# Clamp and scale of block maxima moved from the vector engine to GpSimd, in an attention block with an FP4-quantised feed-forward network

## Chip, cores and metric

One Trainium2 chip, a program on 8 cores. Each core works on one batch row; the weights are repeated on every core and the cores exchange nothing. The metric is the device time in microseconds of the slowest core.

## What is computed

Input `y` is (8, 2048, 256), all in float32. The reference, cut to what matters:

```python
q = (y @ Wq + bq) / sqrt(256); k = y @ Wk + bk; v = y @ Wv + bv
w = softmax(causal(q @ k.T)); x = layernorm(y + (w @ v) @ Wo + bo)

def fp4_quant_dequant(x):              # blocks of 16 along the last dim
    scale = maximum(max(abs(xb)) / 6.0, 1e-12)
    xn = xb / scale
    return GRID[searchsorted(MID, abs(xn))] * sign(xn) * scale

def fp4_linear(x, w): return fp4_quant_dequant(x) @ fp4_quant_dequant(w).T
h = silu(fp4_linear(x, w_gate)) * fp4_linear(x, w_up)      # 256 -> 704
out = layernorm(x + fp4_linear(h, w_down))                  # 704 -> 256
```

So three things are quantised in blocks of 16: the weights (once), `x` after the first layer norm (once for each tile of 128 rows) and `h` (once for each tile).

## The kernel before

The 2048 rows are 16 tiles of 128. All five engine queues run through the same slots, numbered s = 0 to 28, with the order in each slot written out by hand; engines keep in step through semaphores alone, and each queue is worked strictly in order. In slot s, tile s goes through scores and softmax and tile s-1 through the product with the values (PV) and the first layer norm. Tile s-9 has its gate and up products, tile s-10 its `h` quantised, tile s-11 its down product. Slots 0 to 15 have attention scores in them, slots 9 to 24 have a gate product; from slot 17 on a shorter order is used (`step_alone`).

A float32 product is made as three matmuls of a high and a low part. The high part is copied out of PSUM by ScalarE, and VectorE (DVE) subtracts it to give the low part; `rest_of_v`, `rest_of_x`, `rest_of_p`, `rest_of_h`, `rest_of_work` and `rest_of_w` are these subtractions (v_lo, xT_lo, pT_lo, hT_lo, yT_lo or qT_lo, wgu_lo or wd_lo). `rest_of_work` is for the projection of later tiles' queries and the turning of their inputs ("pair" and "piece"), done beside slots 0 to 11.

Quantising a part takes a chain: maximum of each block (DVE, `tensor_reduce`), clamp and scale (DVE, `tensor_scalar`), reciprocal (DVE), multiplication by it, absolute value (ScalarE), adding and taking away a large number so that it rounds, and multiplication by the scale. For the tiles of `x`, DVE makes the maxima, clamp and reciprocal at the end of slot s-1 (`x_maxima`, `x_inverse`), and GpSimd (POOL) multiplies early in slot s (`xv_divided`). `X_SLOT` gives the slot: one tile in slots 7 to 10, two in slots 11 to 15, one in slots 16 and 17.

The weights are quantised in three parts of 128 x 1408: FIRST before slot 0, SECOND (in slots 0 to 3) and DOWN (slots 3 to 7). `w_inverse` is two DVE clamps, one for the scale and one for the divisor, and a reciprocal. `w_added_magic`, `w_rounded_magic` and `w_scaled` are three POOL passes over all of a part. PE then turns the parts unit by unit: units 0 and 1 (FIRST) in slots 3 and 4, units 2 to 5 (SECOND) in slots 5, 6 and 7, units 6 to 9 (DOWN) in slots 8 and 9.

POOL in a slot, in this order: `hv_divided` of `h`, `xv_divided`, in odd slots `residual` (bias added to two tiles of input), `hv_added`, `hp_rounded`, `hq_scaled`, the weight passes of the slot, `xq_scaled`, and `root` (a power for the layer norms).

Of the kernel before, what the change touches and what calls it, by code (L numbers as in the profile page):

```python
# [18 lines left out]
ALU = mybir.AluOpType  # L19
# [4 lines left out]
P = 128  # L24
SEQ, H, INNER = 2048, 256, 704
# [8 lines left out]
BLOCK = 16  # L34
# [9 lines left out]
N_SLOTS = LEAD + LN2  # L44
# [26 lines left out]
UNIT_SLOT_END = max(UNITS_LAST) + 1  # L71


SECOND_MAX_SLOT, SECOND_INVERSE_SLOT, SECOND_DIVIDE_SLOT, SECOND_SIZE_SLOT, SECOND_ADD_SLOT, SECOND_SCALE_SLOT = 0, 0, 1, 1, 2, 3
DOWN_MAX_SLOT, DOWN_INVERSE_SLOT, DOWN_DIVIDE_SLOT, DOWN_SIZE_SLOT, DOWN_ADD_SLOT, DOWN_SCALE_SLOT = 3, 4, 4, 5, 6, 7


def groups(i):
# [7 lines left out]
def program(nc, y, Wq, bq, Wk, bk, Wv, bv, Wo, bo, wg, wu, wd, out):  # L86
    ctx = ExitStack()
    with ctx:
        def sb(name, shape, dt=F32):
            return ctx.enter_context(nc.sbuf_tensor(name, shape, dt))  # L90

        def sem(name):
            return ctx.enter_context(nc.semaphore(name))
# [42 lines left out]
        st1, st2 = sb("st1", [P, 6]), sb("st2", [P, 6])  # L136
        moments = sb("moments", [P, SLOTS, 2, 2])
        ve, rstd = sb("ve", [P, SLOTS, 2]), sb("rstd", [P, SLOTS, 2])
        xamax = sb("xamax", [P, H // BLOCK])
        xinv, xsize = (sb(n, [P, 4, H // BLOCK]) for n in ("xinv", "xsize"))  # L140
        hamax, hinv = (sb(n, [P, INNER // BLOCK]) for n in ("hamax", "hinv"))
        xscale, hscale = sb("xscale", [P, 2, H // BLOCK]), sb("hscale", [P, 2, INNER // BLOCK])
# [67 lines left out]
        hT_lo_set = sem("hT_lo_set")  # L210
        h_done = sem("h_done")
        ln1 = sem("ln1")
        x_scale = sem("x_scale")
        h_scale = sem("h_scale")
        h_magic = sem("h_magic")
        ln2 = sem("ln2")
# [79 lines left out]
        def x_at_slot(s):  # L296

            return [m for m in range(TILES) if X_SLOT[m] == s]
# [48 lines left out]
        def after(tile, each=1, more=None):  # L347

            return tile * each + (each if more is None else more)
# [15 lines left out]
        def wait(eng, semaphore, value):  # L365
            if value > 0:
                eng.wait_ge(semaphore, value)
# [51 lines left out]
            return (h_quant, 4 * tile + stage) if tile < LAST else (h_quant_end, stage)  # L419

        def xv_divided(eng, m):
            wait(eng, x_scale, after(m, 3))
            eng.tensor_tensor(blocks(xv[:, m % 2, :]), blocks(nx1[:, m % N_SLOTS, :]), spread(xinv[:, m % 4, :], H // BLOCK),
                              ALU.mult).then_inc(x_at(m, 0)[0], 1)

# [70 lines left out]
        def hq_scaled(eng, m, cols=slice(0, INNER)):  # L496
# [5 lines left out]
                              spread(hscale[:, m % 2, scales], (cols.stop - cols.start) // BLOCK),  # L502
                              ALU.mult).then_inc(h_at(m, 0)[0], 1)


        def w_divided(eng, n):
            eng.wait_ge(w_quant[n], W_INV)
# [78 lines left out]
        def _(pool):  # L586
# [31 lines left out]
            def weights(s):  # L618

                if s == -1:  # L620
                    w_added_magic(pool, FIRST)
                    w_rounded_magic(pool, FIRST)
                    w_scaled(pool, FIRST)
                elif s == SECOND_ADD_SLOT:
                    w_added_magic(pool, SECOND)
                    w_rounded_magic(pool, SECOND)
                elif s == SECOND_SCALE_SLOT:
                    w_scaled(pool, SECOND)
                elif s == DOWN_DIVIDE_SLOT:
                    w_divided(pool, DOWN)  # L630
                elif s == DOWN_ADD_SLOT:
                    w_added_magic(pool, DOWN)
                    w_rounded_magic(pool, DOWN)
                elif s == DOWN_SCALE_SLOT:
                    w_scaled(pool, DOWN)

            def first_roots():

# [9 lines left out]
            def step(s):  # L648
                m4, t = tile_at(s, H_QUANT), attention_at(s)
                if m4 == 0:  # L650
                    pool.wait_ge(turned_ffn, len(units))
                    pool.memset(hq[:, :, INNER:KD * P], 0.0).then_inc(consts_set, 1)
                if m4 is not None and m4 < LAST:
                    hv_divided(pool, m4)
                for m in x_at_slot(s):
                    xv_divided(pool, m)
                if s % 2 == 1 and s // 2 + 1 < PAIRS:
                    residual(s // 2 + 1)
                if s == EARLY + 1:
                    first_roots()  # L660
                if m4 is not None and m4 < LAST:
                    if not h_by_vector(m4):
                        hv_added(pool, m4)
                        hp_rounded(pool, m4)
                    hq_scaled(pool, m4)
                weights(s)
                for m in x_at_slot(s):
                    xq_scaled(pool, m)
                if EARLY < s <= LAST + LN2 + LEAD:
                    root(s)  # L670
# [215 lines left out]
        def _(dve):  # L886
# [5 lines left out]

            def w_inverse(n):

                sixth = -SIXTH / NUDGE
                dve.wait_ge(w_quant[n], W_MAX)
                dve.tensor_scalar(wscale[:, n, :], winv[:, n, :], sixth, 6e-12 * sixth,
                                  ALU.mult, ALU.min).then_inc(w_quant[n], 1)
                dve.wait_ge(w_quant[n], W_SCALE)
                dve.tensor_scalar(winv[:, n, :], winv[:, n, :], SIXTH * NUDGE, 1e-12 * NUDGE,  # L900
                                  ALU.mult, ALU.max).then_inc(w_quant[n], 1)
                dve.wait_ge(w_quant[n], W_DIV)
                dve.reciprocal(winv[:, n, :], winv[:, n, :]).then_inc(w_quant[n], 1)

# [5 lines left out]
            def rest_of_work(kind, which, bank=psC):  # L910
# [4 lines left out]
                else:  # L915
# [21 lines left out]
            dve.tensor_tensor(wvo_lo[:, :, H:H + 1], column, wvo_hi[:, :, H:H + 1].bitcast(F32),  # L937
                              ALU.subtract).then_inc(attn_w, 1)
            w_maxima(FIRST)
            w_inverse(FIRST)  # L940
            rest_of_work(*first_work[2])
            rest_of_work(*first_work[3], psB)
# [8 lines left out]
            def weights(s):  # L951

                if s == SECOND_MAX_SLOT:
                    w_maxima(SECOND)
                if s == SECOND_INVERSE_SLOT:
                    w_inverse(SECOND)
                if s == SECOND_DIVIDE_SLOT:
                    w_divided(dve, SECOND)
                if s == SECOND_ADD_SLOT:
                    w_magics(dve, SECOND)  # L960
                if s == DOWN_MAX_SLOT:
                    w_maxima(DOWN)
                if s == DOWN_INVERSE_SLOT:
                    w_inverse(DOWN)
                if s == DOWN_ADD_SLOT:
                    w_magics(dve, DOWN)
# [87 lines left out]

            def x_maxima(tile):
                wait(dve, nx1_set, after(tile))
                block_max(x_scale, nx1[:, tile % N_SLOTS, :], xamax[:, :])

            def x_inverse(tile):
                wait(dve, x_scale, after(tile, 3, 1))  # L1060
                wait(dve, xscale_set, after(tile - 4))
                if tile >= 4:
                    wait(dve, *x_at(tile - 4, 1))
                dve.tensor_scalar(xsize[:, tile % 4, :], xamax[:, :], SIXTH * NUDGE, 1e-12 * NUDGE,  # L1064
                                  ALU.mult, ALU.max).then_inc(x_scale, 1)
                wait(dve, x_scale, after(tile, 3, 2))
                dve.reciprocal(xinv[:, tile % 4, :], xsize[:, tile % 4, :]).then_inc(x_scale, 1)

            def maximum(t, prev, m4):

# [29 lines left out]
            def step(s):  # L1100
# [8 lines left out]
                if m6 is not None and t is None:  # L1109
                    residual2(m6)  # L1110
                rest_of_p(prev, 0)
                rest_of_p(prev, 1)
                if t is not None:
                    maximum(t, prev, m4)
# [38 lines left out]
                    rest_of_w(n)  # L1153
                for m in x_at_slot(s + 1):
                    x_maxima(m)
                    x_inverse(m)

            def step_alone(s):
                m3, m4, m5, m6 = (tile_at(s, lag) for lag in (GATE, H_QUANT, DOWN_AT, LN2))
                at_end = m4 == LAST or m5 == LAST  # L1160
                if m6 is not None and not at_end:
                    residual2(m6)
                if m5 is not None:
                    rest_of_h(m5, 0)
                    rest_of_h(m5, 1)
                m2 = tile_at(s + 1, GATE)
                if m2 is not None:
                    rest_of_x(m2)
                if m6 is not None and not at_end:
                    stats2(m6)  # L1170
                if m4 is not None:
                    h_added_by_vector(dve, m4)
                if m6 is not None and not at_end:
                    moments2(m6)
                if m4 is not None:
                    h_rounded_by_vector(dve, m4)
                for m in x_at_slot(s):
                    xv_rounded(dve, m)
                if m4 == LAST:
                    hq_scaled(dve, LAST, slice(0, h_cut(LAST)))  # L1180
                    hq_scaled(dve, LAST, slice(h_cut(LAST), INNER))
                if m6 is not None and at_end:
                    residual2(m6)
                    stats2(m6)
                    moments2(m6)
                if m3 is not None:
                    gated_product(m3)
                    h_maxima(m3)
                    h_inverse(m3)
                if m3 == LAST:  # L1190
                    hv_divided(dve, LAST)
# [380 lines left out]
```

## Time and profile before

| | us |
|---|---|
| three runs | 311.79, 311.93, 318.97; median 311.93 |
| the profiled execution's own time | 312.25 |
| span of its slowest core (core 4) | 310.5 |
| spans of the eight cores | 306.5 to 310.5 |
| granted clock of TensorE, mean of core 4 | 0.984 |

The profile is of core 4 in one execution. Its span runs from the first to the last instruction; some 1.8 us of the execution's time lie around it. PE is TensorE's matmuls, PEld its weight loads, ACT is ScalarE, SP issues the DMAs.

### The profile page before, as it was taken

To read this page: it belongs to the slowest core of one execution; us is meant where nothing else is said; L and a number is where in the kernel's file an instruction comes from. 1 tells how busy PE (TensorE), PEld (TensorE's weight loads), DVE (VectorE), ACT (ScalarE), POOL (GpSimd) and SP (SyncE) were. 2 spreads that over 40 slices of the span, in tenths; PEclk is the share of its full clock that TensorE was granted. 3 is DMA by queue.
4 is the path that set the end of the run, shared out by engine and by line. 5 is a ranking of instruction groups with operands and counts; after the bars stand their busy time and mean duration, and the time that the engine had idled before them with its cause. 6 is when DMAs were issued, how large, how long until landed. Compare 5 with 4: busy or idle time off the path is not lost.

```text
span 310.5 us, 5097 instructions; the slowest of 8 cores (306.5 to 310.5 us)
## 1 busy us (share of the span) xinstructions
PE 273.9 (88%) x1848; PEld 255.9 (82%) x1848; DVE 239.6 (77%) x517; ACT 161.9 (52%) x344; POOL 145.9 (47%) x136
## 2 busy tenths in 40 slices
PE   2598399998597999899999999999799889999963
PEld 1486298897596989689998998989799889999952
DVE  0257989978778686768969699696848989999893
ACT  2234174465436675647384682937534545555444
POOL 3002959608824046573546655345426445444512
PEclk9989989999979999999999999999999999999999
DMA  4870001101000000000000000000000000000001
GB/s 100 254 230 2 0 0 35 37 0 36 0 0 2 1 10 2 0 3 8 0 11 1 2 25 2 25 0 3 26 2 25 17 19 17 19 17 20 18 34 51
DMA packets 9194, 8.18 MB, mean 26 GB/s; under 512 B 1553, under 2 KB 8914, under 8 KB 9170
## 3 DMA queue, kind: packets, MB, share of 16 engines
q1 hardware_dynamic: 8352, 7.87, 8.2%
q8 instruction: 14, 0.23, 0.3%
q10 hardware_dynamic: 818, 0.00, 0.1%
q14 instruction: 10, 0.08, 0.1%
HBM read 5.31 MB, written 2.10 MB: 24 GB/s over the span
## 4 chain that ended last, share of the span: by engine, by line
PE 41%; DVE 40%; issue 6%; ACT 6%; DMA 3%; POOL 2%; SPq 0%; POOLq 0%; DVEq 0%; ACTq 0%
PE psS L1203 7%; PE psS L1207 6%; PE psS L1204 6%; PE psO L1207 4%; PE psO L1203 4%; PE psO L1204 4%; DVE xsize L1064 4%; DMA y_in<-in_L_attn_y_all 3%; DVE chunk_max L1085 3%; DVE pT_lo L973 3%; DVE hamax L994 3%; DVE ffn L1038 3%; ACT probs L818 2%; DVE hT L990 2%; PE psS L1219 2%
## 5 line engine op out<-in xcount | busy, mean ns | idle before, releaser
L1203 PE MATMUL psO<-v_hi,pT_hi 128*128 128x256 f32 x136 | 39.7, 292 | 1.9 <-DVE pT_lo L973 1.9
L818 ACT ACTIVATE probs<-psS,exp_bias 128x128 f32<-128x128 f32 (+15 forms) x16 | 18.7, 1169 | 39.7 <-DVE exp_bias L1097 39.7
L1207 PE MATMUL psO<-v_hi,pT_lo 128*128 128x256 f32 x136 | 38.6, 284 | 0.0
L1204 PE MATMUL psO<-v_lo,pT_hi 128*128 128x256 f32 x136 | 38.6, 284 | 0.0
L1203 PE MATMUL psS<-wgu_hi,xT_hi 128*128 128x352 f32 x96 | 31.9, 332 | 1.6 <-DVE xT_lo L984 1.6
L501 POOL TENSOR_TENSOR hq<-ffn,hscale 128x704 f32<-128x704 f32 x15 | 20.9, 1395 | 23.7 <-DVE ffn L483 22.8
L438 POOL TENSOR_TENSOR xq<-xq,xscale 128x256 f32<-128x256 f32 x16 | 10.2, 637 | 46.5 <-DVE xq L432 46.5
L1203 PE MATMUL psS<-yT_hi,qT_hi 128*128 128x512 f32 (+3 forms) x80 | 31.5, 394 | 0.4 <-DVE qT_lo L917 0.3
L1204 PE MATMUL psS<-wgu_lo,xT_hi 128*128 128x352 f32 x96 | 31.1, 324 | 0.0
L1207 PE MATMUL psS<-wgu_hi,xT_lo 128*128 128x352 f32 x96 | 31.0, 323 | 0.0
L1207 PE MATMUL psS<-yT_hi,qT_lo 128*128 128x512 f32 (+3 forms) x80 | 29.2, 365 | 0.0
L1204 PE MATMUL psS<-yT_lo,qT_hi 128*128 128x512 f32 (+3 forms) x80 | 29.2, 365 | 0.0
L1203 PEld LDWEIGHTS psO<-v_hi,pT_hi 128*128 128x128 f32 x136 | 26.0, 191 | 2.7 <-DVE pT_lo L973 2.4
L472 POOL TENSOR_TENSOR ffn<-ffn,hinv 128x704 f32<-128x704 f32 x15 | 20.9, 1391 | 14.9 <-DVE hinv L1053 14.9
L1204 PEld LDWEIGHTS psO<-v_lo,pT_hi 128*128 128x128 f32 x136 | 26.1, 192 | 0.2
L1207 PEld LDWEIGHTS psO<-v_hi,pT_lo 128*128 128x128 f32 x136 | 26.0, 191 | 0.0
L736 ACT ACTIVATE pT_hi<-psA 128x512 fp32r<-128x512 f32 (+3 forms) x24 | 13.3, 553 | 22.3 <-PE psA L1332 22.2
L1203 PE MATMUL psO<-wd_hi,hT 128*128 128x256 f32 x84 | 23.9, 284 | 1.1 <-DVE hT L990 1.1
L1207 PE MATMUL psO<-wd_hi,hT 128*128 128x256 f32 x84 | 23.7, 282 | 0.0
L1204 PE MATMUL psO<-wd_lo,hT 128*128 128x256 f32 x84 | 23.6, 281 | 0.0
L615 POOL TENSOR_TENSOR y_in<-y_in,vbias 128x512 f32<-128x512 f32 x8 | 11.7, 1459 | 24.6 <-DVE vbias L948 24.6
L1085 DVE TENSOR_REDUCE chunk_max<-psS 128x1 f32<-128x512 f32 (+2 forms) x36 | 21.8, 619 | 1.6 <-PE psS L1207 1.2
(216 smaller groups left out, 887.9 us busy)
## 6 DMA issues: line engine op xcount, KB each, us to landing
y_in<-in_L_attn_y_all SPq DMA_DIRECT2D x8, 256.0 KB, 8.0
out<-x SPq DMA_DIRECT2D x16, 128.0 KB, 1.7
hq<-in_L_ffn_w_down SPq DMA_DIRECT2D x1, 704.0 KB, 9.1
ffn<-in_L_ffn_w_gate SPq DMA_DIRECT2D x1, 640.0 KB, 8.3
ffn<-in_L_ffn_w_up SPq DMA_DIRECT2D x1, 640.0 KB, 9.1
hT_x<-hT SPq DMA_DIRECT2D x12, 32.0 KB, 1.8
probs<-in_L_attn_Wq SPq DMA_DIRECT2D x1, 256.0 KB, 3.0
probs<-in_L_attn_Wk SPq DMA_DIRECT2D x1, 256.0 KB, 5.2
```

Source lines behind the costliest of these rows:

```text
L438: eng.tensor_tensor(blocks(xq[:, m % X_SLOTS, :]), blocks(xq[:, m % X_SLOTS, :]), spread(xscale[:, m % 2, :], H // BLOCK), ALU.mult).then_ ...
L472: eng.tensor_tensor(blocks(hv), blocks(h), spread(hinv[:, :], INNER // BLOCK), ALU.mult).then_inc(h_at(m, 0)[0], 1)
L501: eng.tensor_tensor(blocks(hq[:, m % 2, cols]), blocks(hp[:, cols].bitcast(F32)), spread(hscale[:, m % 2, scales], (cols.stop - cols.start ...
L615: pool.tensor_tensor(y_pair(pair), y_pair(pair), vbias[:, :].unsqueeze(1).broadcast_to([P, 2, H]), ALU.add).then_inc(yb_set, 1)
L736: act.activation(pT_hi[:, slot, 0:w], psAB(g)[:, 0:w], ACT.Copy).then_inc(pT_hi_set, 1)
L818: act.activation(probs[:, t % 2, 0:(t + 1) * P], psS[:, moved(t):moved(t) + (t + 1) * P], ACT.Exp, bias=exp_bias[:, t % 2:t % 2 + 1], accu ...
L973: dve.tensor_tensor(pT_lo[:, slot, 0:w], psAB(g)[:, 0:w], pT_hi[:, slot, 0:w].bitcast(F32), ALU.subtract).then_inc(pT_lo_set, 1)
L1064: dve.tensor_scalar(xsize[:, tile % 4, :], xamax[:, :], SIXTH * NUDGE, 1e-12 * NUDGE, ALU.mult, ALU.max).then_inc(x_scale, 1)
L1085: dve.tensor_reduce(chunk_max[:, c:c + 1], psS[:, lo:hi], AX.X, ALU.max).then_inc(max_part, 1)
L1203: pe.matmul(dst, a_hi, b_hi, start=first, stop=False)
L1204: pe.matmul(dst, a_hi, b_lo, start=False, stop=False)
L1207: return pe.matmul(dst, a_lo, b_hi, start=False, stop=last)
```

## The change

Three things:

1. Tiles of `x`: DVE writes the block maxima straight into `xsize`. POOL clamps and scales them in place (`x_bounded`), after `hv_divided` and ahead of `xv_divided` of the same slot. DVE takes the reciprocal in slot s, between the first and the second `rest_of_p`, and not at the end of slot s-1. In `step_alone` it comes after `residual2`.
2. Weight parts SECOND and DOWN: the two clamps of each go from DVE to POOL (`w_bounds`), at the end of POOL's slot. FIRST keeps them on DVE.
3. Slots. SECOND: maxima 0 to 1, reciprocal 0 to 2, division 1 to 2, size 1 to 2, adding 2 to 3, scaling stays in 3. DOWN: maxima stay in 3, reciprocal and division in 4, size in 5, adding in 6; scaling goes from 7 to 6.

```diff
-SECOND_MAX_SLOT, SECOND_INVERSE_SLOT, SECOND_DIVIDE_SLOT, SECOND_SIZE_SLOT, SECOND_ADD_SLOT, SECOND_SCALE_SLOT = 0, 0, 1, 1, 2, 3
-DOWN_MAX_SLOT, DOWN_INVERSE_SLOT, DOWN_DIVIDE_SLOT, DOWN_SIZE_SLOT, DOWN_ADD_SLOT, DOWN_SCALE_SLOT = 3, 4, 4, 5, 6, 7
+SECOND_MAX_SLOT, SECOND_DIVIDE_SLOT, SECOND_SIZE_SLOT, SECOND_ADD_SLOT, SECOND_SCALE_SLOT = 1, 2, 2, 3, 3
+DOWN_MAX_SLOT, DOWN_DIVIDE_SLOT, DOWN_SIZE_SLOT, DOWN_ADD_SLOT, DOWN_SCALE_SLOT = 3, 4, 5, 6, 6
...
         def xv_divided(eng, m):
-            wait(eng, x_scale, after(m, 3))
+            wait(eng, x_inv_set, after(m))
...
+        def w_bounds(eng, n):
+            sixth = -SIXTH / NUDGE
+            eng.wait_ge(w_quant[n], W_MAX)
+            eng.tensor_scalar(wscale[:, n, :], winv[:, n, :], sixth, 6e-12 * sixth,
+                              ALU.mult, ALU.min).then_inc(w_quant[n], 1)
+            eng.wait_ge(w_quant[n], W_SCALE)
+            eng.tensor_scalar(winv[:, n, :], winv[:, n, :], SIXTH * NUDGE, 1e-12 * NUDGE,
+                              ALU.mult, ALU.max).then_inc(w_quant[n], 1)
...
@@ GpSimd, weights(s): every elif becomes an if @@
+                if s == SECOND_MAX_SLOT:
+                    w_bounds(pool, SECOND)
                 if s == SECOND_ADD_SLOT:
                     w_added_magic(pool, SECOND)
                     w_rounded_magic(pool, SECOND)
                 if s == SECOND_SCALE_SLOT:
                     w_scaled(pool, SECOND)
+                if s == DOWN_MAX_SLOT:
+                    w_bounds(pool, DOWN)
...
+            def x_bounded(m):
+                wait(pool, x_max_set, after(m))
+                pool.tensor_scalar(xsize[:, m % 4, :], xsize[:, m % 4, :], SIXTH * NUDGE, 1e-12 * NUDGE,
+                                   ALU.mult, ALU.max).then_inc(x_size_set, 1)
...
                     hv_divided(pool, m4)
+                for m in x_at_slot(s):
+                    x_bounded(m)
                 for m in x_at_slot(s):
                     xv_divided(pool, m)
...
@@ VectorE @@
             w_maxima(FIRST)
+            w_bounds(dve, FIRST)
             w_inverse(FIRST)
...
-                if s == SECOND_INVERSE_SLOT:
+                if s == SECOND_DIVIDE_SLOT:
                     w_inverse(SECOND)
-                if s == SECOND_DIVIDE_SLOT:
                     w_divided(dve, SECOND)
...
             def x_maxima(tile):
                 wait(dve, nx1_set, after(tile))
-                block_max(x_scale, nx1[:, tile % N_SLOTS, :], xamax[:, :])
+                wait(dve, xscale_set, after(tile - 4))
+                wait(dve, x_inv_set, after(tile - 4))
+                block_max(x_max_set, nx1[:, tile % N_SLOTS, :], xsize[:, tile % 4, :])
 
             def x_inverse(tile):
-                wait(dve, x_scale, after(tile, 3, 1))
-                wait(dve, xscale_set, after(tile - 4))
+                wait(dve, x_size_set, after(tile))
                 if tile >= 4:
                     wait(dve, *x_at(tile - 4, 1))
-                dve.tensor_scalar(xsize[:, tile % 4, :], xamax[:, :], SIXTH * NUDGE, 1e-12 * NUDGE,
-                                  ALU.mult, ALU.max).then_inc(x_scale, 1)
-                wait(dve, x_scale, after(tile, 3, 2))
-                dve.reciprocal(xinv[:, tile % 4, :], xsize[:, tile % 4, :]).then_inc(x_scale, 1)
+                dve.reciprocal(xinv[:, tile % 4, :], xsize[:, tile % 4, :]).then_inc(x_inv_set, 1)
...
                 rest_of_p(prev, 0)
+                for m in x_at_slot(s):
+                    x_inverse(m)
                 rest_of_p(prev, 1)
...
                 for m in x_at_slot(s + 1):
                     x_maxima(m)
-                    x_inverse(m)
```

## Rows read from the trace of the kernel before

**Rows 1.** The page: busy time and share of PE; chain that ended last, by line

```profile
PE 273.9 (88%) x1848; PEld 255.9 (82%) x1848; DVE 239.6 (77%) x517; ACT 161.9 (52%) x344; POOL 145.9 (47%) x136
...
PE psS L1203 7%; PE psS L1207 6%; PE psS L1204 6%; PE psO L1207 4%; PE psO L1203 4%; PE psO L1204 4%; DVE xsize L1064 4%; DMA y_in<-in_L_attn_y_all 3%; DVE chunk_max L1085 3%; DVE pT_lo L973 3%; DVE hamax L994 3%; DVE ffn L1038 3%; ACT probs L818 2%; DVE hT L990 2%; PE psS L1219 2%
```

**Rows 2.** Busy time by stretch: length, PE, PEld, DVE, ACT, POOL, clock, DMA

```profile
86.00:88.00 2.00, 2.00 (x8) 2.00 (x8) 1.93 (x6) 1.27 (x4) 1.87 (x3) 0.50 0.00 0
...
168.00:187.00 19.00, 19.00 (x134) 17.77 (x133) 15.67 (x39) 11.96 (x24) 10.89 (x11) 1.00 0.04 11
```

**Rows 3.** PE's instructions in order of time, those that had to wait

```profile
38.05 1.11 PE L1241 MATMUL psC<-ident,y_in 128*128 128x128 f32 x4 [5.40 <-DVE yT_lo L913]
...
115.45 0.44 PE L1332 MATMUL psA<-ident,probs 128*128 128x128 f32 x2 [0.65 <-DVE pT_lo L973]
...
132.49 0.55 PE L1332 MATMUL psA<-ident,probs 128*128 128x128 f32 x3 [1.66 <-DVE pT_lo L973]
...
225.00 0.43 PE L1203 MATMUL psS<-wgu_hi,xT_hi 128*128 128x352 f32 x1 [1.61 <-DVE xT_lo L984]
```

**Rows 4.** DVE in order of time, slots 0 to 4: start, duration, instruction

```profile
30.92 1.61 DVE L890 TENSOR_REDUCE winv<-ffn 128x88 f32<-128x1408 f32 x1
...
33.53 3.19 DVE L900 TENSOR_SCALAR winv<-winv 128x88 f32<-128x88 f32 x1
...
37.37 0.63 DVE L913 TENSOR_TENSOR yT_lo<-psC,yT_hi 128x512 fp32r<-128x512 f32 x1
...
39.08 1.72 DVE L508 TENSOR_TENSOR ffn<-ffn,winv 128x1408 f32<-128x1408 f32 x1
...
44.12 0.88 DVE L513 TENSOR_SCALAR nx<-nx 128x1408 fp32r<-128x1408 f32 x1
45.52 0.75 DVE L917 SCALAR_TENSOR_TENSOR qT_lo<-psC,qbias,qT_hi 128x512 fp32r<-128x512 f32 x1 [0.52 <-ACT qT_hi L686]
...
49.23 1.61 DVE L890 TENSOR_REDUCE winv<-hq 128x88 f32<-128x1408 f32 x1
...
55.58 0.20 DVE L897 TENSOR_SCALAR c<-winv 128x88 f32<-128x88 f32 x1
...
57.10 0.69 DVE L913 TENSOR_TENSOR yT_lo<-psC,yT_hi 128x512 fp32r<-128x512 f32 x1 [0.35 <-ACT yT_hi L682]
```

**Rows 5.** POOL in order of time, slots 0 and 1

```profile
33.51 3.15 POOL L521 TENSOR_TENSOR ffn<-hT,ffn 128x1408 f32<-128x1408 f32 x1
36.73 2.59 POOL L525 TENSOR_TENSOR ffn<-ffn,c 128x1408 f32<-128x1408 f32 x1
39.28 2.68 POOL L615 TENSOR_TENSOR y_in<-y_in,vbias 128x512 f32<-128x512 f32 x1
```

**Rows 6.** The clamp of the x tiles, all 16: ns least, median, most

```profile
L1064 DVE TENSOR_SCALAR xsize<-xamax x16: 175/863/2636, 74.4 to 239.7; 128x16 f32<-128x16 f32 x16
```

**Rows 7.** DVE and POOL in order of time, slot 6 and start of slot 7

```profile
69.54 0.88 DVE L513 TENSOR_SCALAR hT<-hT 128x1408 fp32r<-128x1408 f32 x1
...
73.82 3.21 POOL L521 TENSOR_TENSOR hq<-hT,hq 128x1408 f32<-128x1408 f32 x1
...
74.43 2.64 DVE L1064 TENSOR_SCALAR xsize<-xamax 128x16 f32<-128x16 f32 x1
...
78.14 0.55 DVE L973 TENSOR_TENSOR pT_lo<-psB,pT_hi 128x384 fp32r<-128x384 f32 x1
```

**Rows 8.** POOL's groups by shape: count, busy us, mean ns, idle before

```profile
L472 POOL TENSOR_TENSOR ffn<-ffn,hinv 128x704 f32<-128x704 f32 x15 | 20.9, 1391 | 14.9 <-DVE hinv L1053 14.9
L646 POOL TENSOR_TENSOR rstd<-ve,minus_half 128x2 f32<-128x2 f32 x21 | 14.7, 701 | 11.9 <-ACT ve L793 11.8
...
L517 POOL TENSOR_TENSOR ffn<-ffn,nx 128x1408 f32<-128x1408 f32 x1 | 3.2, 3242 | 3.1 <-DVE nx L513 3.1
...
L592 POOL TENSOR_SCALAR_AFFINE_SELECT ident<-ident 128x128 f32<-128x128 f32 x1 | 0.3, 293 | 0.2 <-POOL mask L589 0.2
```

**Rows 9.** ACT in order of time, slot 0

```profile
31.39 0.59 ACT L682 ACTIVATE yT_hi<-psC 128x512 fp32r<-128x512 f32 x1
```

More of the change, by code:

```diff
@@ L138, in program @@
         ve, rstd = sb("ve", [P, SLOTS, 2]), sb("rstd", [P, SLOTS, 2])
-        xamax = sb("xamax", [P, H // BLOCK])
         xinv, xsize = (sb(n, [P, 4, H // BLOCK]) for n in ("xinv", "xsize"))
@@ L212, in program @@
         ln1 = sem("ln1")
-        x_scale = sem("x_scale")
+        x_max_set = sem("x_max_set")
+        x_size_set = sem("x_size_set")
+        x_inv_set = sem("x_inv_set")
         h_scale = sem("h_scale")
@@ L623, in weights @@
                     w_scaled(pool, FIRST)
-                elif s == SECOND_ADD_SLOT:
+                if s == SECOND_MAX_SLOT:
+                    w_bounds(pool, SECOND)
+                if s == SECOND_ADD_SLOT:
                     w_added_magic(pool, SECOND)
                     w_rounded_magic(pool, SECOND)
-                elif s == SECOND_SCALE_SLOT:
+                if s == SECOND_SCALE_SLOT:
                     w_scaled(pool, SECOND)
-                elif s == DOWN_DIVIDE_SLOT:
+                if s == DOWN_MAX_SLOT:
+                    w_bounds(pool, DOWN)
+                if s == DOWN_DIVIDE_SLOT:
                     w_divided(pool, DOWN)
-                elif s == DOWN_ADD_SLOT:
+                if s == DOWN_ADD_SLOT:
                     w_added_magic(pool, DOWN)
                     w_rounded_magic(pool, DOWN)
-                elif s == DOWN_SCALE_SLOT:
+                if s == DOWN_SCALE_SLOT:
                     w_scaled(pool, DOWN)
+            def x_bounded(m):
+                wait(pool, x_max_set, after(m))
+                pool.tensor_scalar(xsize[:, m % 4, :], xsize[:, m % 4, :], SIXTH * NUDGE, 1e-12 * NUDGE,
+                                   ALU.mult, ALU.max).then_inc(x_size_set, 1)
             def first_roots():
@@ L893, in w_inverse @@
             def w_inverse(n):
[L895 to L901, printed above, removed]
                 dve.wait_ge(w_quant[n], W_DIV)
@@ L962, in weights @@
                     w_maxima(DOWN)
-                if s == DOWN_INVERSE_SLOT:
+                if s == DOWN_DIVIDE_SLOT:
                     w_inverse(DOWN)
@@ L1162, in step_alone @@
                     residual2(m6)
+                for m in x_at_slot(s):
+                    x_inverse(m)
                 if m5 is not None:
```

## The prediction

> **What bounds the kernel now.** I read the page first, then the busy time by stretch, PE's waits, and DVE and POOL in order of time. PE is busy for 273.9 us, 88%, but the chain that ended last has many DVE lines, and one is odd: `xsize`, a clamp of 128 x 16 numbers, is 4% of the span, some 12 us [rows 1]. Its 16 instances take 0.175 us at least and 2.64 us at most, 0.863 in the median [rows 6]. So most of them are held up while they run. The reader can see by what: the longest starts at 74.43 and ends at 77.07, just when POOL's pass that started at 73.82 ends (77.03) [rows 7]. In slot 0 a clamp of the weights starts at 33.53 and takes 3.19 us, and POOL's pass runs from 33.51 to 36.66 [rows 4, 5]. A DVE `tensor_scalar` in SBUF waits for POOL's running instruction. That is what the change attacks, and the time it could free on DVE is large: 16 clamps of `x` at 0.175 us and not at 0.863 would save about 11 us.
>
> What it is worth is set by the stretch. In the slots with a feed-forward part PE has nearly no idle time: 19.00 of 19.00 us from 168 to 187 [rows 2]. From 98 to 241 us PE waited for DVE behind such clamps three times: 0.65, 1.66 and 1.61 us [rows 3]. Before slot 9 it is otherwise: DVE is the path, and PE follows.
>
> **Part 1, slot 0.** The maxima, both clamps and the reciprocal of SECOND leave slot 0. They start at 30.92 and the next piece, yT_lo, starts at 37.37 [rows 4]. Its high part is ready at 31.39 + 0.59 = 31.98 [rows 9], so yT_lo can start at about 32.05: DVE is 5.3 us ahead, and PE's wait of 5.40 us goes [rows 3]. In slot 1 the maxima (1.61) take the place of the division (1.72), so DVE stays 5.3 ahead.
>
> **Part 2, slot 2: a new wait.** DVE came to the weights of slot 2 at 44.12 [rows 4], now at 38.8. There it takes the reciprocal, for which POOL's clamps must be done. POOL's three passes of FIRST are not moved; the last ends at 36.73 + 2.59 = 39.3, and `residual` stands between. It took 2.68 us, as it was held up by DVE's division at 39.08 [rows 4, 5]; without that I take 1.3 (half of a pass of 1408 by the same engine). Then two clamps. The trace has no `tensor_scalar` on POOL. Bounds: 0.29 us for a one-input pass over 128 x 128, and 0.70 for 128 x 2 by `pow` [rows 8]. I take 0.29, as a clamp has one input and no power; fewer elements could make it 0.1 less, and below nothing it can't go. POOL is done at 39.3 + 1.3 + 0.6 = 41.2, and DVE has waited 2.4 us. Then follow 0.65 us of reciprocal (36.72 to 37.37 in slot 0) and 1.65 of division. POOL's next instruction, the `residual` of slot 3, has nothing to wait for and starts at 41.2 too, so the division starts behind it, 0.6 us late. DVE gets to qT_lo at 44.1; before it was 45.52 [rows 4]. Ahead: 1.4 us.
>
> The Trainium skill (SBUF — State Buffer, section "SBUF: two separate sides") says that the port pair that DVE and GpSimd share is locked for a whole instruction, also by a DVE operation with two SBUF inputs, not only by a clamp. The trace agrees in one direction, the 2.68 us above. Without the rule for two inputs the 0.6 us would not be there, and the sum would be 0.6 lower.
>
> **Part 3, slots 3 and 4: the largest new wait.** The DVE pass `w_magics` of SECOND (0.88) is now in slot 3, ahead of the maxima of DOWN; that costs 0.9 and leaves 0.5 us ahead. From it POOL needs: 0.9 for it to end, then 3.24, 3.2 and 2.59 for adding, rounding and scaling (now all in slot 3), 0.6 for the clamps of DOWN and some 0.2 of hand-overs, 10.7 in all [rows 5, 8]. DVE needs from the same start 0.8, and then what lies between the maxima of DOWN and the clamp in slot 4, 55.58 - 49.23 = 6.35 [rows 4]: 7.15. So DVE waits 3.55 us. What goes from it is the two clamps (0.20 each and a hand-over, 0.45) and the wait of 0.35 for yT_hi ahead of 57.10. Balance: -0.5 + 3.55 - 0.8 = 2.25 us behind. Behind DVE's wait stand yT_lo, wgu_lo and the first layer norm of the slot, for which ACT and PE wait in turn. Slots 5 and 6 keep this distance: the chain exp_bias, exp, high part, low part runs as before. POOL's own division of DOWN only moves along.
>
> **Part 4, slots 6 and 7: the second.** `w_magics` of DOWN starts at 69.54. POOL then has three passes, not two, before it gets to `x_bounded` of tile 0: 0.9 + 3.24 + 3.2 + 2.6 + 0.3 + 0.2 = 10.4. DVE is at the new reciprocal after 78.14 - 69.54 = 8.6, less the clamp (2.65) and reciprocal (0.2) that stood there: 5.75 [rows 7]. It waits 4.7 us in place of 2.64. pT_lo of the second group comes at 10.4 + 0.2 = 10.6, not 8.6: 2.0 more. Balance 4.25 us behind. Queued behind on POOL are `xv_divided`, `residual` and the roots. ScalarE wants their result late in slot 7, after the exponential, which is 4.25 us later too; I cost that at nothing, and up to 0.5 us if it is not so.
>
> PE's clock. From 86 to 88 us it is at 0.50, so 1.2 GHz, after two idle stretches of PE in slot 7 [rows 2]. These get longer and come later; the cold stretch probably moves with them, at no net price. The cold one after slot 0's wait may move to slot 3, where DVE has no use for PE's haste. I take zero, with 2 us for the range.
>
> **Part 5, slots 8 to 17.** In slots 10 to 15 DVE no longer stands still behind `hv_divided` (1.39) [rows 8]; the reciprocals also go behind the first pT_lo. POOL's clamps come 1.4 + 0.6 = 2.0 us after hinv, and DVE has four to six instructions to do before it gets there (xamax, v_lo, xT_lo, the first pT_lo), which at up to the 0.55 us of a pT_lo [rows 7] I estimate at 1.7 to 2.7 us; so it hardly waits. PE's three waits of 0.65, 1.66 and 1.61 end sooner than PE gets there: gain 3.9. More is not to be had, since PE is busy all the time. In slots 11 and 13 some of DVE's gain goes again, as `xv_divided` and `residual` now run when `h_magics`, a `tensor_scalar`, wants to. In slot 17 DVE waits for POOL as long as it did in the clamp: 0 to 0.1 gained. Gain of this part 4.0; between 0 (DVE's chain fills it again) and 5.
>
> **Sum.** 4.25 - 4.0 = +0.2 us on 312.25, so 312.5 for such an execution. The median of the runs is 0.3 below the profiled one: 312.1.
>
> **Rivals.**
> - Faster: POOL is not late. If its passes are done when DVE asks, slot 0 gives 5.3, tile 0's clamp 2.5, part 5 4.0: 312.1 - 11.8 = 300.3. It is decided by whether the three passes of SECOND take less than DVE's 7.15 us. The rows say 10.7. Chance 0.12.
> - The waits of slots 4 and 7 are there but PE, busy almost all of slots 3 to 6, would have set the pace anyway, and only about half of the 5.5 us shows; part 5 is as forecast, and a little more of the hidden gaps: 308.5. Against it: PE was released by DVE in those slots. Chance 0.18.
> - Slower than before: the POOL queue sets the early slots, and late ones return nothing. A clamp on POOL at 0.70 adds 0.8 in slot 2, 0.8 in slot 4 and 0.4 in slot 7, together 2.0; part 5 gives 0, because PE's 19.00 of 19.00 leaves nothing and the reciprocal in the middle of slots makes DVE wait again: 312.1 + 4.0 + 2.0 = 318.1. It decides from clamps of 0.7 us on. Chance 0.15, half of it beyond 2%.
> - The change doesn't do what it says, as POOL's clamp is itself held up by DVE: at slot starts DVE has no two-input or clamp instruction, so this is in the last rival.
>
> **Chances.** Forecast 0.55 (310 to 314.5 by the bounds of its small terms). About 2%, 6.2 us, is what a measurement of this kernel can tell from no change, so 305.7 and 318.1 divide: faster 0.14, same 0.77, slower 0.09. The range, 306 to 317, leaves out the first rival and half of the slower one.
>
> **What would show it.** Slot 0: yT_lo near 32. Slot 2: a DVE wait of 2.4 us for POOL. Slot 4: one of 3.5. Slot 7: one of 4.7, its release by `x_bounded`. After 115 us: PE's three waits gone, and about 1.6 us less DVE time in each slot with two tiles. The forecast is wrong if POOL's passes overlap otherwise, if a clamp on POOL costs over 0.5 us, or if PE stays cold for longer than now.

## The result and the profile after

The changed kernel takes 312.45 us (median of 20 runs), the one before 311.69 in the same comparison: ratio 1.0033, interval 1.0017 to 1.0049. The ratio compares the normal executions of both kernels; some executions of either run several per cent longer, with the cores of one die at a lower granted clock, and are left out of it. The forecast was 312.1. So the change makes the kernel 0.3% slower, about 1 us, although it frees over 11 us of DVE's time. The profiled execution took 311.77 us with a span of 310.0 on core 5, against 312.25 and 310.5.

The page of the changed kernel, DVE's busy time and the chain:

```profile
PE 276.2 (89%) x1848; PEld 258.1 (83%) x1848; DVE 223.3 (72%) x497; ACT 161.9 (52%) x344; POOL 151.3 (49%) x156
...
PE 59%; DVE 19%; POOL 12%; issue 4%; ACT 3%; DMA 3%; SPq 0%; DVEq 0%; ACTq 0%; POOLq 0%
PE psS L1219 10%; PE psS L1223 10%; PE psS L1220 10%; PE psO L1219 6%; PE psO L1223 6%; PE psO L1220 6%; DMA y_in<-in_L_attn_y_all 3%; POOL ffn L532 2%; POOL ffn L528 2%; PE psA L1348 2%; PE psS L1235 2%; POOL ffn L536 2%; PE psA L1397 2%; PE psB L1348 2%; DVE hamax L1009 1%
```

DVE is 16 us less busy than in [rows 1], and `xsize` is out of the chain. In its place stand POOL's three passes over a weight part (L528, L532, L536), 2% each. DVE's work got shorter, and POOL's queue came onto the path.

**Time by slot.** Slot 0 starts anywhere from 24.4 to 30.1 us, as the inputs land. From there on nearly all slots repeat to some hundredths of a microsecond from core to core. The exceptions are slot 2 of the kernel before (4.86 us on core 4, 5.15 to 5.37 on the others) and slot 8 of the changed one. So I measured each from the start of one v_lo subtraction on DVE to the next one's (medians of the eight cores, us):

| slots | before | after | difference |
|---|---|---|---|
| 0 | 7.83 | 2.54 | -5.29 |
| 1 | 4.77 | 4.66 | -0.11 |
| 2 | 5.27 | 9.32 | +4.05 |
| 3 | 5.83 | 6.64 | +0.81 |
| 4 | 6.30 | 9.55 | +3.25 |
| 5, 6 | 17.59 | 14.63 | -2.96 |
| 7 | 9.86 | 14.47 | +4.61 |
| 8, 9 | 27.00 | 26.48 | -0.52 |
| 10, 11 | 35.83 | 32.45 | -3.38 |
| 12 to 14 | 55.94 | 54.81 | -1.13 |
| 15, 16 | 18.70 | 19.33 | +0.63 |
| rest | 85.91 | 85.94 | +0.03 |

(The row of slots 15 and 16 ends at an xT_lo. In the old order the clamp of tile 0 counts to slot 6, in the new one its wait to slot 7, so the rows 5, 6 and 7 belong together: +1.65.) Slots 0 to 7 sum to +4.36, the rest to -4.37. The rows follow DVE's progress and not PE's, so a wait of PE that goes need not show in the row of its own time.

DVE in order of time in the changed kernel, where it answers [rows 4, 7]; the bracket is the idle time before and its releaser:

```profile
29.73 0.69 DVE L928 TENSOR_TENSOR yT_lo<-psC,yT_hi 128x512 fp32r<-128x512 f32 x1 [1.01 <-ACT yT_hi L704]
...
39.60 0.70 DVE L918 RECIPROCAL winv<-winv 128x88 f32<-128x88 f32 x1 [3.10 <-POOL winv L514]
40.34 2.05 DVE L519 TENSOR_TENSOR ffn<-ffn,winv 128x1408 f32<-128x1408 f32 x1
...
57.40 0.70 DVE L918 RECIPROCAL winv<-winv 128x88 f32<-128x88 f32 x1 [4.15 <-POOL winv L514]
...
80.95 0.25 DVE L1080 RECIPROCAL xinv<-xsize 128x16 f32<-128x16 f32 x1 [4.78 <-POOL xsize L654]
```

POOL at the same places, to be read beside [rows 5]:

```profile
37.09 1.29 POOL L626 TENSOR_TENSOR y_in<-y_in,vbias 128x512 f32<-128x512 f32 x1
38.46 0.51 POOL L511 TENSOR_SCALAR c<-winv 128x88 f32<-128x88 f32 x1
39.06 0.51 POOL L514 TENSOR_SCALAR winv<-winv 128x88 f32<-128x88 f32 x1
39.65 1.26 POOL L626 TENSOR_TENSOR y_in<-y_in,vbias 128x512 f32<-128x512 f32 x1
...
46.98 3.21 POOL L528 TENSOR_TENSOR ffn<-ffn,nx 128x1408 f32<-128x1408 f32 x1 [6.07 <-DVE nx L524]
50.27 3.22 POOL L532 TENSOR_TENSOR ffn<-nx,ffn 128x1408 f32<-128x1408 f32 x1
53.57 2.61 POOL L536 TENSOR_TENSOR ffn<-ffn,c 128x1408 f32<-128x1408 f32 x1
56.26 0.51 POOL L511 TENSOR_SCALAR c<-winv 128x88 f32<-128x88 f32 x1
...
77.97 2.59 POOL L536 TENSOR_TENSOR hq<-hq,c 128x1408 f32<-128x1408 f32 x1
80.64 0.27 POOL L654 TENSOR_SCALAR xsize<-xsize 128x16 f32<-128x16 f32 x1
```

The three new waits are 3.10, 4.15 and 4.78 us. Each time DVE waits for a small clamp that stands behind large passes. With the second wait the clamp could have begun long before 56.26: the maxima that it reads were there at about 48.4, when POOL was in the first of three passes.

PE's waits in the changed kernel, against [rows 3]:

```profile
43.10 0.79 PE L1219 MATMUL psC<-yT_hi,wqk_hi 128*128 128x512 f32 x1 [3.81 <-DVE qT_lo L932]
...
81.66 0.39 PE L1219 MATMUL psO<-v_hi,pT_hi 128*128 128x256 f32 x1 [2.73 <-DVE pT_lo L988]
86.85 0.88 PE L1282 MATMUL psS<-ident,ffn 128*128 128x128 f32 x3 [3.70 <-DVE wgu_lo L923]
...
224.47 0.43 PE L1219 MATMUL psS<-wgu_hi,xT_hi 128*128 128x352 f32 x1 [0.16 <-DVE xT_lo L999]
```

The wait of 5.40 us has become one of 3.81 five microseconds later. From slot 10 on, PE's waits of 0.65, 1.66 and 1.61 us [rows 3] have become nothing, nothing and 0.16; a wait of 0.2 us at 130 us was there before too.

**Where the last microsecond is.** The sum over slots is nothing, and yet the kernel is 1 us slower (0.3%). The time is that of the slowest core, and slot 8 is not the same on all cores. From the start of slot 0 to the end, cores take 280.4 to 281.2 us before. After the change five still take 280.5 to 280.9, but cores 3, 4 and 5 take 281.8 to 282.2. Busy time by stretch (length, PE, PEld, DVE, ACT, POOL, granted clock, DMA), first core 5, on which slot 7 began 3.2 us later than on core 0:

```profile
84.00:86.00 2.00, 0.00 (x0) 0.00 (x0) 0.52 (x1) 2.00 (x5) 1.41 (x1) 0.50 0.00 0
88.00:90.00 2.00, 2.00 (x11) 2.00 (x11) 1.97 (x6) 1.46 (x6) 1.02 (x2) 0.50 0.00 0
90.00:92.00 2.00, 2.00 (x9) 2.00 (x8) 1.51 (x4) 1.09 (x2) 1.06 (x3) 0.50 0.00 0
```

and then core 0:

```profile
84.00:86.00 2.00, 2.00 (x11) 2.00 (x10) 1.90 (x6) 1.17 (x4) 0.17 (x1) 0.50 0.00 0
86.00:88.00 2.00, 2.00 (x14) 2.00 (x13) 1.51 (x5) 1.56 (x4) 1.38 (x3) 0.81 0.00 0
88.00:90.00 2.00, 2.00 (x13) 1.74 (x12) 1.53 (x5) 0.00 (x0) 0.62 (x1) 1.00 0.00 0
```

From the start of slot 7 to the end of slot 8, PE is at 1.2 GHz for 3.4 us in all on core 0 and for 10.2 us on core 5. Slot 8 takes 11.36 us on the one and 12.76 on the other; cores 3, 4 and 5 have 12.5 to 12.8, and these include the slowest. The length of the low stretch alone doesn't decide: cores 3 and 4 had 6.8 us of it, and so had cores 1, 2, 6 and 7, where slot 8 took only 11.2 to 11.5. On cores 3, 4 and 5 it reached 2.8 to 3.3 us into slot 8, on the other five 0.5 us at most. Before, all eight cores were low for 3.4 us and slot 8 took 11.6 on each.

### The profile page after: what moved, and what is told of

Same layout as the page of the kernel before. It is cut to its first block, busy times and chain, and to the rows that moved or that the text cites. A ratio compares the mean times of both kernels' runs of the same rounds, so it can differ in the third digit from the quotient of the medians.

```text
span 310.0 us, 5109 instructions; the slowest of 8 cores (305.3 to 310.0 us)
## 1 busy us (share of the span) xinstructions
PE 276.2 (89%) x1848; PEld 258.1 (83%) x1848; DVE 223.3 (72%) x497; ACT 161.9 (52%) x344; POOL 151.3 (49%) x156
## 4 chain that ended last, share of the span: by engine, by line
PE 59%; DVE 19%; POOL 12%; issue 4%; ACT 3%; DMA 3%; SPq 0%; DVEq 0%; ACTq 0%; POOLq 0%
PE psS L1219 10%; PE psS L1223 10%; PE psS L1220 10%; PE psO L1219 6%; PE psO L1223 6%; PE psO L1220 6%; DMA y_in<-in_L_attn_y_all 3%; POOL ffn L532 2%; POOL ffn L528 2%; PE psA L1348 2%; PE psS L1235 2%; POOL ffn L536 2%; PE psA L1397 2%; PE psB L1348 2%; DVE hamax L1009 1%
## 5 line engine op out<-in xcount | busy, mean ns | idle before, releaser
L439 POOL TENSOR_TENSOR xq<-xq,xscale 128x256 f32<-128x256 f32 x16 | 10.2, 638 | 51.1 <-DVE xq L433 51.1
L1223 PEld LDWEIGHTS psO<-v_hi,pT_lo 128*128 128x128 f32 x136 | 26.4, 194 | 0.0
L767 ACT ACTIVATE hT<-psA 128x512 fp32r<-128x512 f32 (+1 forms) x16 | 9.4, 589 | 24.7 <-PE psA L1397 24.7
```

Of the source, the lines that this page charges most:

```text
L439: eng.tensor_tensor(blocks(xq[:, m % X_SLOTS, :]), blocks(xq[:, m % X_SLOTS, :]), spread(xscale[:, m % 2, :], H // BLOCK), ALU.mult).then_ ...
L767: act.activation(hT_hi[:, cols], bank, ACT.Copy).then_inc(hT_hi_set, 1)
L1223: return pe.matmul(dst, a_lo, b_hi, start=False, stop=last)
```

## Experiments

All ratios are to the kernel before, from runs on the same chip as it. Slot times are medians over the cores of the one execution that was profiled.

**e1_x_part** undoes the weights part. The clamps of `x` stay on POOL.

```diff
-SECOND_MAX_SLOT, SECOND_DIVIDE_SLOT, ... = 1, 2, 2, 3, 3
-DOWN_MAX_SLOT, DOWN_DIVIDE_SLOT, ... = 3, 4, 5, 6, 6
+SECOND_MAX_SLOT, SECOND_INVERSE_SLOT, ... = 0, 0, 1, 1, 2, 3
+DOWN_MAX_SLOT, DOWN_INVERSE_SLOT, ... = 3, 4, 4, 5, 6, 7
-    w_bounds(pool, SECOND); w_bounds(pool, DOWN)
+    w_bounds(dve, n)                # in w_inverse(n)
```

> The x part alone: clamps of x on GpSimd, reciprocals moved, weights and their slots as before. Theory (queue order): late slots give 4.4 us as in the changed kernel, slot 7 waits for two passes in place of three and is 0.5 us shorter than before; together 5 us less, ratio 0.984. Rival (the late gain needs the freed early slots, or PE's clock sets the total): ratio 0.995 to 1.000.

Measured 0.9839 (0.9797 to 0.9881), 307.04 us. Slots 5 to 7 take 26.4 us, before 27.45; slots 10 and 11 take 32.44, as in the changed kernel. The reciprocal of tile 0 still waits, for two passes in place of three:

```profile
77.26 0.25 DVE L1077 RECIPROCAL xinv<-xsize 128x16 f32<-128x16 f32 x1 [2.13 <-POOL xsize L650]
```

**e2_w_part** is the other half: new slots and POOL's weight clamps, `x` as before (the reverse edit for `x_bounded` and `x_inverse`).

> The weights part alone: clamps of parts two and three on GpSimd and the new slots, x tiles as before. Theory: slots 0 to 4 sum to 2.7 us more than before, slot 7 as before, late slots as before; ratio 1.009, and up to 1.013 if PE stays at the lower clock longer on some cores. Rival (the weights part gains on its own, since slot 0 gives 5.3 us): ratio 0.985.

Measured 1.0095 (1.0070 to 1.0121), 313.94 us. Slots 0 to 4 are those of the changed kernel (2.54, 4.66, 9.33, 6.64, 9.55), the later ones those of before, except slot 8. It takes 10.43 us on five cores, which have no low clock there, and 11.6 on the three that have 3.4 us of it, as all had before. So the halves are -1.6% and +0.95%. They don't sum to +0.3%: tile 0's clamp waits for a third pass only when both are made.

**e7_x_place** asks what of the x part helps. Weights as before; the clamp stays on DVE but moves with the reciprocal behind the first pT_lo.

```diff
-    for m in x_at_slot(s): x_bounded(m)          # POOL
 def x_inverse(tile):                             # DVE, behind rest_of_p(prev, 0)
+    dve.tensor_scalar(xsize[:, tile % 4, :], xsize[:, tile % 4, :], ...)
     dve.reciprocal(xinv[:, tile % 4, :], xsize[:, tile % 4, :])
```

> Weights as before; the x clamps stay on the vector engine but stand at the new place, in the next slot behind the first pT_lo. Theory that the place is what helps (GpSimd's hv_divided has ended by then): late slots 4 us shorter, as in the x part alone; ratio 0.985 to 0.988. Rival (the engine matters, not the place): the clamps are blocked again by the next GpSimd instruction; ratio 0.995 to 1.000.

Measured 0.9821 (0.9802 to 0.9840), 305.50 us. The clamp itself, all 16 of it, to compare with [rows 6]:

```profile
L1071 DVE TENSOR_SCALAR xsize<-xsize x16: 110/167/1846, 74.6 to 233.8; 128x16 f32<-128x16 f32 x16
```

The median went from 863 to 167 ns, on the same engine, though one clamp is still held up for 1.85 us. `hv_divided` has simply ended by then. It does at least as well as with POOL clamping: what helped was the place in the slot, and the change of engine was not needed.

**e8_w_dve** asks the same of the weights: the changed kernel, with the clamps of SECOND and DOWN on DVE in the new slots.

```diff
-    w_bounds(pool, SECOND); w_bounds(pool, DOWN)
+    w_bounds(dve, n)                # in w_inverse(n)
```

> The changed kernel, but with the clamps of weight parts two and three back on the vector engine, in the new slots. Theory (where the passes stand is what costs, not which engine clamps): the clamps are blocked by GpSimd's passes and the wait in slot 4 is still 2.5 to 3 us, that of slot 2 1 to 2 us; 1.5 to 2.5 us less than the changed kernel, ratio to before 0.996. Rival (GpSimd's clamps queued behind passes are the whole loss): the waits of slots 2 and 4 go, 7 us less, ratio 0.981.

Measured 0.9958 (0.9938 to 0.9978), 309.54 us; slot 2 takes 8.04 us and slot 4 takes 8.43. DVE and then POOL in slots 3 and 4 of it:

```profile
53.00 0.38 DVE L511 TENSOR_SCALAR c<-winv 128x88 f32<-128x88 f32 x1
53.42 2.64 DVE L514 TENSOR_SCALAR winv<-winv 128x88 f32<-128x88 f32 x1
```

```profile
50.11 3.21 POOL L532 TENSOR_TENSOR ffn<-nx,ffn 128x1408 f32<-128x1408 f32 x1
53.40 2.60 POOL L536 TENSOR_TENSOR ffn<-ffn,c 128x1408 f32<-128x1408 f32 x1
```

The second clamp ends at 56.06, as POOL's pass does at 56.00. A clamp on POOL waits in the queue behind the passes, one on DVE is blocked by the pass that runs; of the 3.25 us that slot 4 lost, the engine accounts for 1.1.

**e3_between** changes only POOL's order in slot 3.

```diff
     w_added_magic(pool, SECOND)
+    w_bounds(pool, DOWN)
     w_rounded_magic(pool, SECOND)
     w_scaled(pool, SECOND)
-    w_bounds(pool, DOWN)
```

> The changed kernel with GpSimd's clamps of part three between the adding and the rounding pass of part two, not behind all three. Theory: the vector engine's wait of 4.15 us in slot 4 goes, slot 4 takes 5.8 us and not 9.55; 3.7 us less than the changed kernel, ratio to before 0.991. Rival (PE and ScalarE would set slots 4 to 6 anyway, the wait only fills slack): half or less shows, ratio 0.997 to 1.000.

Measured 0.9922 (0.9889 to 0.9954), 308.67 us. Slot 4 takes 6.30 us, exactly as before the change, and not the 5.8 that I expected: DVE then waits for ScalarE's yT_hi, which absorbed what the clamps gave. So the place of the clamps in POOL's queue was all of the 3.25 us. Slot 8 takes 11.9 us in this execution, where the changed kernel has 11.4; four cores have 10.2 us of low clock.

**e4_scale7** puts DOWN's scaling back into slot 7.

```diff
-... DOWN_ADD_SLOT, DOWN_SCALE_SLOT = 3, 4, 5, 6, 6
+... DOWN_ADD_SLOT, DOWN_SCALE_SLOT = 3, 4, 5, 6, 7
```

> The changed kernel with the scaling pass of part three back in slot 7. Theory: the clamp of tile 0 waits for two passes, not three; slot 7 takes 11.8 us and not 14.5; 2.7 us less than the changed kernel, ratio to before 0.994. Rival (PE's lower clock in slots 7 and 8 sets them, not the wait): slot 8 gives it back, ratio 1.000 to 1.003.

Measured 0.9940 (0.9912 to 0.9969), 309.76 us. Slot 7 takes 11.76 us and the wait is 2.11, so the slot is 2.7 us shorter, as expected. It also shows the clock at its clearest. The same stretch on cores 1 and 4 of one execution, columns as above:

```profile
86.00:90.00 4.00, 4.00 (x29) 3.74 (x27) 3.83 (x12) 2.15 (x7) 2.29 (x5) 1.00 0.00 0
```

```profile
86.00:90.00 4.00, 4.00 (x19) 4.00 (x18) 3.42 (x10) 2.80 (x7) 2.10 (x4) 0.50 0.00 0
```

PE is busy throughout on both, with 29 matmuls against 19. Core 1 had no low clock there and slot 8 took 10.28 us; core 4 had 6.8 us of it and took 12.72. All eight cores of this execution, with the same instructions, fall into three groups: 10.3 us for slot 8 on the two without a low clock, 11.6 on the two with 3.4 us, 12.4 to 12.7 on the four with 6.8 us.

**e9_busy** fills PE's idle stretches of the changed kernel's slot 7. The extra products are of no use to the result.

```diff
+def keep_busy(count):
+    for n in range(count):
+        pe.matmul(psA[:, :], wqk_hi[:, 0, 0:P], yT_hi[:, 0, 0:ROWS], start=True, stop=True)
...
+    if s == 7: keep_busy(10)         # behind the first PV group
+    if s == 7: keep_busy(15)         # ahead of unit 5
```

> The changed kernel with 25 products into a bank that nobody reads, in PE's two idle stretches of slot 7, so that PE has nearly no idle time there. Theory (the time beyond the sum of the slots is PE at the lower clock in slots 8 and 9, on some cores for 8 to 10 us): slots 8 and 9 together take 25.5 us or less on all cores where they took 26.3 to 27.8, and the whole 1 to 1.5 us less, ratio 0.999. Rival (the granted clock has nothing to do with it, or idle stretches aren't what lowers it): no difference to the changed kernel, 1.003, or a loss because the extra products delay real ones.

Measured 1.0009 (0.9980 to 1.0038), 311.44 us. Slot 8 takes 10.27 to 10.29 us on all eight cores, and none has a low clock in it. The expectation for slots 8 and 9 together failed on three of eight cores: five have 25.3, three have 26.9, as PE waits in slot 9 and the clock falls there. Core 5 of this kernel:

```profile
100.00:102.00 2.00, 0.69 (x5) 0.69 (x6) 1.97 (x6) 1.80 (x6) 1.20 (x2) 1.00 0.00 0
102.00:104.00 2.00, 2.00 (x6) 1.57 (x5) 1.54 (x4) 0.60 (x1) 1.28 (x4) 0.52 0.01 4
```

The median slots 8 and 9 are 1.1 us shorter, but the slowest core often is one of the three. The ratio is 0.24% below that of the changed kernel, and the intervals overlap, so a gain in the whole time isn't shown.

**f1_best** and **f2_best** are versions to beat both. f1_best takes the x clamps of e7_x_place, POOL's clamps of DOWN as in e3_between and these two moves:

```diff
@@ POOL, slot 1 @@
+    w_bounds(pool, SECOND)           # ahead of residual(1), not behind
@@ POOL, DOWN @@
-    slot 6: w_added_magic, w_rounded_magic, w_scaled
+    slot 6: w_added_magic
+    slot 7: w_rounded_magic, w_scaled
```

> A version to beat both: the changed kernel with the x clamps on the vector engine at the new place, GpSimd's clamps of part two ahead of the bias addition of slot 1, those of part three between adding and rounding, and rounding and scaling of part three in slot 7 behind tile 0. Theory: slot 2 1.9 us, slot 4 3.7 us and slot 7 4.8 us less than the changed kernel; 10.4 us in all, ratio to before 0.970. Rival (with the queue waits gone PE's idle time or clock takes over in slots 2 to 8): ratio 0.980 to 0.985.

Measured 0.9810 (0.9769 to 0.9851), 305.64 us: the number is the rival's, the cause is in the main another one. Slots 2 and 4 came as reckoned (8.10, 6.30), but slot 7 took 12.47 us, not 9.7. DVE and then POOL in it:

```profile
77.70 0.85 DVE L430 SCALAR_TENSOR_TENSOR xv<-xq,xv 128x256 f32<-128x256 f32 x1
78.59 2.70 DVE L433 SCALAR_TENSOR_TENSOR xq<-xq,xv 128x256 f32<-128x256 f32 x1
```

```profile
75.08 3.19 POOL L532 TENSOR_TENSOR hq<-hT,hq 128x1408 f32<-128x1408 f32 x1
78.35 2.66 POOL L536 TENSOR_TENSOR hq<-hq,c 128x1408 f32<-128x1408 f32 x1
```

The rounding of tile 0 takes 0.42 us where nothing is in its way. It is no clamp: it reads two tensors in SBUF. I had moved a pass onto an instruction of the kind that is blocked too. The rival's part is smaller: slot 8 takes 10.3 us, 1.1 less than in the changed kernel, and slot 9 takes 16.6, 1.6 more, with a low clock in slot 9 on all eight cores. So f2_best moves this pass once more, and FIRST's scaling pass with it:

```diff
@@ POOL, end of slot 7, behind xq_scaled and root @@
+    w_scaled(pool, DOWN)
@@ POOL, slot 1 @@
     w_bounds(pool, SECOND)
+    w_scaled(pool, FIRST)            # was ahead of slot 0's queue
     residual(1)
```

> As the version f1_best, with two passes moved once more: the scaling pass of part three at the end of slot 7 (in f1_best it blocked the two-input rounding of tile 0 on the vector engine for 2.3 us), and the scaling pass of part one behind GpSimd's clamps of part two in slot 1. Theory: slot 7 takes 9.8 us and not 12.5, slot 2 6.8 us and not 8.1; 4 us less than f1_best, ratio to before 0.968 to 0.972. Rival (another instruction is blocked in its place, as happened in f1_best): ratio 0.978 to 0.981.

Measured 0.9744 (0.9690 to 0.9799), 303.56 us, the fastest. Slot 2 takes 6.74 us and slot 7 takes 10.18; but slot 8 takes 12.5, so that not all of it arrives and the ratio is a little above what I expected. DVE and then POOL in slot 8:

```profile
82.72 2.30 DVE L1074 TENSOR_SCALAR xsize<-xsize 128x16 f32<-128x16 f32 x1
```

```profile
82.39 2.60 POOL L536 TENSOR_TENSOR hq<-hq,c 128x1408 f32<-128x1408 f32 x1
```

The pass that I moved once more now blocks the clamp of the next tile: 2.30 us where 0.17 is enough, ending at 85.02 as the pass ends at 84.99. That is what the rival said would happen, though the ratio stays below its range. The clock isn't what lengthens slot 8, as it takes 12.5 us on all eight cores, and three of them have no low clock in slots 7 and 8.

**f3_best_busy** adds the products of e9_busy to f2_best.

> f2_best with the 25 products that nobody reads in PE's idle stretches of slot 7. Theory: PE's wait in slot 7 is now short, so there is little low clock to remove and the extra products (5.9 us at the higher level) delay real ones; 0 to 3 us more than f2_best. Rival (the lower clock still costs slots 8 and 9 over a microsecond): 1 us less than f2_best.

Measured 0.9844 (0.9790 to 0.9899), 306.88 us, 3.3 us more than f2_best. Slot 7 takes 12.55 us: 25 products are too many where PE's waits are short, and the clock still falls in slot 9, on five of eight cores, where f2_best had three.

## Why the prediction was right, and where its terms were off

- **Slot 0 gives 5.3 us.** Measured 5.29. The earlier start was there, and e2_w_part shows it alone.
- **Slot 2, a wait of 2.4 us.** Measured 3.10. The mis-sized term is the clamp on POOL, 0.51 us for 88 elements and not 0.29; two of them and their hand-overs make 1.2 us where I had 0.6. It lay inside the bounds (up to 0.70) but far from the value I took. DVE's division then took 2.05 us, so 0.4 of blocking by `residual`, where I had reckoned 0.6. The slot as a whole came out as forecast (+3.9 reckoned, +4.05 measured), and that was luck: the waits on core 4, from which I reckoned, make slot 2 of the kernel before 0.4 us shorter than on the median core, which hid most of the missing 0.7.
- **The blocking of two-input instructions.** The Trainium skill (SBUF — State Buffer, section "SBUF: two separate sides") has the shared ports locked for a whole instruction, also by a DVE instruction with two SBUF inputs. The traces agree with GpSimd first too: the division here, and above all the 2.70 us in f1_best.
- **Slot 4, a wait of 3.55 us, net 2.75.** Measured 4.15 and 3.25; the same clamps make the difference. e3_between shows cause and size: reordering POOL alone takes away all of the 3.25.
- **Slot 7, a wait of 4.7 us.** Measured 4.78. e4_scale7 takes 2.7 us off with one digit. I reckoned 2.0 us more for slots 5 to 7 together and they took 1.65 more.
- **Slots 0 to 7 together +4.25.** Measured +4.36. The rival that PE would have set the pace anyway is wrong: of 4.15 us of wait that e3_between removed, 3.25 came out of slot 4, and of 2.67 that e4_scale7 removed, all came out of slot 7. The "faster" rival had its condition right (passes done in time); f2_best goes that way and ends 3 us above its 300.3.
- **Late slots -4.0.** Measured -4.37 from medians. That PE's three waits would go held, and in size too: they shrank by 3.8 us, and from the start of slot 10 to the end the kernel took 3.8 us less. So did the warning on `h_magics`: in slot 11 it took 1.57 us, not 0.52. The cause, as I put it, was imprecise. I tied this gain to clamps on POOL plus reciprocals moved; e7_x_place shows that the place of the clamp is enough.
- **PE's clock at no net price.** This step failed. The cold stretch didn't only move, it grew, and on three of eight cores slot 8 took 12.5 to 12.8 us in place of 11.6: 0.9 to 1.2 us more. These stayed at 1.2 GHz for 6.8 to 10.2 us after slot 7's start in place of 3.4, well into slot 8. The sum over slots is zero without it, and the measured +1.0 us fits it. e2_w_part, e4_scale7 and e9_busy tie slot 8's length to the clock; that this alone makes the whole +0.3% was not shown by itself. I had put the term at zero with 2 us for the range, so the total stayed in it: it is near the forecast because the terms that missed are small or cancel.
- The slower rival put the threshold at clamps of 0.7 us and no late gain. Neither came.

## What to carry to other kernels

A DVE instruction that is slow on tiny data is blocked by what GpSimd runs beside it. First try another place for it, at which GpSimd's instruction has ended: here this alone gave 1.8%, with no change of engine. Handing the work to GpSimd only turns blocking into queueing, and in a queue with passes of 3 us the wait was longer than the block; if it has to be handed over, put it between the passes, as early as its input allows. And before a large pass is moved, look at what will run beside it on DVE: in f1_best the moved pass held up a two-input rounding for 2.3 us, in f2_best a clamp in the next slot for 2.1.

## What the hardware showed that was not expected

- `tensor_scalar` on GpSimd takes 0.51 us for 128 x 88 and 0.27 for 128 x 16 in float32; on DVE it takes 0.20 and 0.17 if nothing blocks it.
- Cores of one execution, with the same instructions, differed in how long they were at the lower clock: in e4_scale7 not at all, 3.4 or 6.8 us from the start of slot 7 to the end of slot 8, and slot 8 took 10.3, 11.6 or 12.4 to 12.7 us accordingly. Where the low stretch had ended by the start of slot 8, as on four cores of the changed kernel, 6.8 us of it went with 11.2 to 11.5. So the time of the slowest core holds a microsecond or two that the profile of another core doesn't show.
